# Weaving a causal attention's tail with the first expert products, and sharing PSUM banks in pairs, in a six-layer decoder block

## The diff under test

In the second attention the three pairs of banks (0 and 1, 2 and 3, 4 and 5) are shared by scores and transposed scores, each taking the pair that was claimed longest ago; the order of TensorE's step changes, and a batch is normalised in the step in which its sums were transposed. The last three steps of the third attention take in the first three row blocks' transposes and the four products of the first expert. The filler of 24 is gone. The rms factors are computed in two parts (batches 0 to 9, then 10 to 15), and batches 0 and 15 are the ones cut in pieces, not 14 and 15. At the opening of the kernel ScalarE gets an early exponential of one element, and a GpSimd fill waits for VectorE's second norm. VectorE's loop over the second attention is unrolled. The diff, cut to its core:

```diff
@@ -61,7 +61,9 @@
-XF_ORDER = [WHOLE] + list(range(WHOLE // 2)) + [WHOLE + 1] + list(range(WHOLE // 2, WHOLE))
+SPLIT = (0, B - 1)
+SOON = 10
+UP_BANK = (1, 2, 3, 0)
...
+def bank_pairs():
+
+
+    pairs, free, since, last0 = {}, [None] * 3, [0, 1, 2], 0
+
+    def claim(x, by):
+        since[x] = max(since) + 1
+        need, free[x] = free[x], by
+        return x, need
+
+    for b in range(B + 3):
+        for what, n in (("s", 0), ("t", 4), ("t", 5), ("s", 1), ("t", 0), ("t", 1), ("s", 2), ("t", 2), ("t", 3), ("s", 3)):
+            if what == "s" and on(b):
+                x, y = (0, 1) if b == 0 or (b, n) == (1, 0) else sorted(range(3), key=lambda i: since[i])[0:2]
+                pairs["s", b, n] = [claim(x, ("nb", 8 * b + 2 * n + 1)), claim(y, ("nb", 8 * b + 2 * n + 2))]
+            m = b - 2 if n > 3 else b - 1
+            if what == "t" and on(m):
+                x = min(range(1 if b >= B else 0, 3), key=lambda i: since[i])
+                pairs["t", m, n] = claim(x, ("ex", 6 * m + n + 1))
+                last0 = 6 * m + n + 1 if x == 0 else last0
+    return pairs, last0
+
+
...
@@ -668,60 +697,60 @@
             def phase_b(b, w, quarter):
                 if on(b - 2):
                     weighted(b - 2, 0, w % 2)
+                    weighted(b - 2, 1, w % 2)
                 if on(b):
                     scores_b(b, 0, w, quarter)
+                pe.wait_ge(Bs["nm"].sem, Bs["nm"].at(b - 2))
                 if on(b - 1):
                     pe.wait_ge(Bs["nb"].sem, Bs["nb"].at(8 * b))
-                    pe.wait_ge(Bs["nm"].sem, Bs["nm"].at(b - 2))
-                    if isinstance(b, int) and b < 3:
+                    if b < 3:
                         pe.wait_ge(Bs["qs"].sem, Bs["qs"].at(b + 1))
-                    T3.transpose(pb[7][0:2 * H, 0:S], b_nb[(w - 1) % 2], ident[0:S, 0:S]).then_inc(Bs["mt"].sem, 1)
+                    T3.transpose(pb[7][0:2 * H, 2 * P:2 * P + S], b_nb[(w - 1) % 2], ident[0:S, 0:S]).then_inc(Bs["mt"].sem, 1)
                 if b == 1:
                     pe.wait_ge(Bs["me"].sem, Bs["me"].at(1))
                     output_a(B - 1)
+                if on(b - 3):
+                    transposes(b_o, S, KT, pb[7]).then_inc(Bs["ot"].sem, 1)
                 if on(b - 2):
                     turned(b - 2, 4, (w - 2) % 4)
-                    weighted(b - 2, 1, w % 2)
-                if on(b - 3):
-                    pe.wait_ge(Bs["nm"].sem, Bs["nm"].at(b - 2))
-                    pe.wait_ge(Bs["me"].sem, Bs["me"].at(least(b, B)))
-                    transposes(b_o, S, KT, pb[7]).then_inc(Bs["ot"].sem, 1)
-                if on(b - 2):
                     turned(b - 2, 5, (w - 2) % 4)
-                if on(b):
-                    scores_b(b, 1, w, quarter)
                 if on(b - 3):
                     pe.wait_ge(Bs["oe"].sem, Bs["oe"].at(b - 2))
-                    if isinstance(b, int) and b == 3:
+                    pe.wait_ge(Bs["me"].sem, Bs["me"].at(min(b, B)))
+                    if b == 3:
                         pe.wait_ge(ld["wx"].sem, 16)
                     products(pb[7][0:S, 0:D], [b_oT[:, k * S:(k + 1) * S] for k in range(KT)],
                              [wx0[:, k, :] for k in range(KT)]).then_inc(Bs["wd"].sem, 1)
+                if on(b):
+                    scores_b(b, 1, w, quarter)
                 if on(b - 1):
                     turned(b - 1, 0, (w - 1) % 4)
+                    turned(b - 1, 1, (w - 1) % 4)
                 if on(b + 1):
                     queries_b(b)
                 if on(b):
                     scores_b(b, 2, w, quarter)
-                if on(b - 1):
-                    turned(b - 1, 1, (w - 1) % 4)
                 if on(b - 2):
                     weighted(b - 2, 2, w % 2)
                     weighted(b - 2, 3, w % 2)
                 if on(b - 1):
                     turned(b - 1, 2, (w - 1) % 4)
-                if on(b):
-                    scores_b(b, 3, w, quarter)
+                    turned(b - 1, 3, (w - 1) % 4)
                 if on(b - 2):
                     pe.wait_ge(Bs["ue"].sem, Bs["ue"].at(b - 1))
-                    pe.wait_ge(Bs["qs"].sem, Bs["qs"].at(least(b + 2, B)))
-                    if isinstance(b, int) and b + 1 >= B:
-                        pe.wait_ge(Bs["xu"].sem, Bs["xu"].at(b - 2))
-                        pe.wait_ge(Bs["me"].sem, Bs["me"].at(min(b, B)))
+                    pe.wait_ge(Bs["qs"].sem, Bs["qs"].at(min(b + 2, B)))
+                    pe.wait_ge(Bs["xu"].sem, Bs["xu"].at(b - 2))
+                    pe.wait_ge(Bs["me"].sem, Bs["me"].at(min(b, B)))
                     for t in range(4):
                         last = T3.transpose(pb[7][0:S, t * P:(t + 1) * P], b_u[:, t * S:(t + 1) * S], ident)
                     last.then_inc(Bs["ut"].sem, 1)
-                if on(b - 1):
-                    turned(b - 1, 3, (w - 1) % 4)
+                if on(b):
+                    scores_b(b, 3, w, quarter)
+
+            def freed(need):
+
+                if need is not None:
+                    pe.wait_ge(Bs[need[0]].sem, Bs[need[0]].at(need[1]))
 
             def scores_b(b, k, w, quarter):
...
@@ -751,12 +781,13 @@
                     pe.wait_ge(Bs["mr"].sem, Bs["mr"].at(64 * (b + 1)))
                 if n == 0 and b == 0:
                     pe.wait_ge(A["nm"].sem, A["nm"].at(2 * B))
-                pe.wait_ge(Bs["ex"].sem, Bs["ex"].at(6 * b + n))
+                x, need = PAIRS["t", b, n]
+                freed(need)
                 for i in range(2):
                     k = 2 * g + i
                     for e in range(2):
                         o = 2 * SLOT * e
-                        last = T3.matmul(pb[4 + e][0:KC, 2 * i * S:2 * (i + 1) * S], b_ctx[w][o:o + 2 * SLOT, k, c * KC:(c + 1) * KC],
+                        last = T3.matmul(pb[2 * x + e][0:KC, 2 * i * S:2 * (i + 1) * S], b_ctx[w][o:o + 2 * SLOT, k, c * KC:(c + 1) * KC],
                                          b_q[w][o:o + 2 * SLOT, k, :, :].rearrange("p g s -> p (g s)"), start=True, stop=True)
...
@@ -855,6 +886,34 @@
                                     [f_xT[q % 4][:, i, k, :] for k in range(KT)], [tern[:, k, :] for k in range(KT)])
                 last.then_inc(Fs["mm"].sem, 1)
 
+            def columns_m(i):
+
+                pe.wait_ge(G["xf"].sem, G["xf"].at(i + 1))
+                if i < 2:
+                    pe.wait_ge(W["ve"].sem, W["ve"].at(B))
+                    dst = pb[1][:, i * KT * S:(i + 1) * KT * S]
+                elif i == 2:
+                    pe.wait_ge(W["xu"].sem, W["xu"].at(B - 2))
+                    dst = pb[0]
+                else:
+                    pe.wait_ge(W["ex"].sem, W["ex"].at(2 * B))
+                    pe.wait_ge(G["xte"].sem, G["xte"].at(i - 1))
+                    dst = pb[4 + i % 2]
+                transposes(g_xf[i % 2], S, KT, dst).then_inc(G["xt"].sem, 1)
+
+            def opening(m):
+
+                if m == 0:
+                    for sem, n in (("e0", 2 + TILES), ("e1", 3), ("e2", 4), ("e3", 3)):
+                        pe.wait_ge(ld[sem].sem, ld[sem].at(16 * n))
+                    pe.wait_ge(G["xte"].sem, G["xte"].at(3))
+                if m == 1:
+                    pe.wait_ge(W["ex"].sem, W["ex"].at(2 * B - 1))
+                if m == 3:
+                    pe.wait_ge(W["xu"].sem, W["xu"].at(B - 1))
+                products(pb[UP_BANK[m]][:, 0:GN], [up0[:, k, m * P:(m + 1) * P] for k in range(KT)],
+                         [m_xfT[:, k, 0:GN] for k in range(KT)]).then_inc(M["up"].sem, 1)
+
             def attention(lo, hi, first, last_step):
                 def live(n):
...
@@ -862,6 +921,12 @@
                 for g in range(first, last_step):
                     if 3 * B <= g < 3 * B + 2:
                         turned_f(g - 3 * B)
+                    if lo == 0 and g == B:
+                        columns_m(0)
+                        columns_m(1)
+                    if lo == 0 and g == B + 1:
+                        opening(0)
+                        opening(1)
                     if live(g):
                         pe.wait_ge(W["qe"].sem, W["qe"].at(g + 1))
...
@@ -906,7 +971,7 @@
                         pe.wait_ge(W["xu"].sem, W["xu"].at(n))
                         pe.wait_ge(W["qr"].sem, W["qr"].at(min(g + 3, hi)))
                         w, width = (wo1, DO) if n < B else (wo4, D) if n < 2 * B else (wo5, D)
-                        products(pb[0][0:S, 0:width], [c_oT[:, m, :] for m in range(KT)],
+                        products(pb[7 if n == B - 1 else 0][0:S, 0:width], [c_oT[:, m, :] for m in range(KT)],
                                  [w[:, m, :] for m in range(KT)]).then_inc(W["wd"].sem, 1)
                     if live(g - 2):
                         n = g - 2
...
+                    if lo == 0 and g == B:
+                        columns_m(2)
+                    if lo == 0 and g == B + 1:
...
+                    if lo == 0 and g == B + 1:
```

(156 more changed lines are left out.)

54 lines of the change are left out of this document (19 added, 35 removed).

## The computation

```python
x = x + linear_attention(layernorm(x))        # 16 heads of 64, causal
x = x + cross_attention(layernorm(x), ctx)    # 375 context rows, 16 heads of 16
x = x + block(layernorm(x))                   # third attention, then the experts
x = x + latent_attention(layernorm(x))        # fourth attention, causal
x = x + window_attention(layernorm(x), ...)   # fifth attention
x = x + ternary_product(layernorm(x))

def block(y):                                 # y = layernorm(x)
    q, k, v = rms(y) @ wq.T, rms(y) @ wk.T, rms(y) @ wv.T      # q, k with an rms norm of each head
    y = y + softmax(causal(q @ k.T / 4)) @ v @ wo.T            # columns 64..255 only
    xf = rms(y) * n2_w                                         # 1792 rows
    w = top2_of(softmax(xf @ gate.T))                          # weights of 4 experts
    o0 = gelu(xf @ e0_up.T) @ e0_down.T
    o1 = silu(xf @ w1.T) * (xf @ w2.T) @ e1_down.T
    o2 = gelu(gelu(gelu(xf @ l1.T) @ l2.T) @ l3.T) @ l4.T
    o3 = gelu(gelu(xf @ d3.T) @ up3.T) @ e3_out.T
    return y + sum(w[i] * o[i])                                # columns 64..255 only
```

## Baseline

| | before |
|---|---|
| median of 3 runs (lowest to highest) | 1384.55 us (1383.4 to 1385.02) |
| the profiled execution's own time | 1383.37 us |
| its span in the profile | 1381.6 us |
| TensorE matmuls busy (PE) | 1315.9 us, 95% |
| VectorE busy (DVE) | 738.9 us, 53% |
| ScalarE busy (ACT) | 514.1 us, 37% |
| granted clock, mean of the span | 0.988 |
| one row maximum of the second attention, VectorE (L1657) | 936 ns, 128 of them |
| one exponential of the second attention, ScalarE (L1308) | 1008 ns, 96 of them |
| one score product of the second attention (L738) | 537 ns, 512 of them |

### Its profile

The page is one execution under the profiler, slowest core; times in us unless marked ns, Lnnn a source line. Parts: engine busy times, 40 slices in busy tenths (PEclk is TensorE's granted clock), DMA queues, the critical chain, the costliest instruction groups (busy, mean ns, idle before and its releaser), DMA issues.

```text
span 1381.6 us, 32117 instructions
## 1 busy us (share of the span) xinstructions
PE 1315.9 (95%) x12761; PEld 997.1 (72%) x12761; DVE 738.9 (53%) x1733; ACT 514.1 (37%) x1073; POOL 286.5 (21%) x381
## 2 busy tenths in 40 slices
PE   6999999998999999889998999999998999999996
PEld 5778877764666665557765899999997677777764
DVE  5666666655666665277753221111112655678886
ACT  2111111102555555346655433323332444443434
POOL 2000000102121121488834000000002000234431
PEclk9999999997999999999999999999999999999999
DMA  7212211012222220012200100000000000000001
GB/s 211 60 42 54 43 32 31 20 29 50 66 55 53 66 51 15 5 44 76 68 15 11 57 1 0 0 2 1 0 0 0 3 6 3 16 13 16 17 7 54
DMA packets 47890, 44.67 MB, mean 32 GB/s; under 512 B 14960, under 2 KB 44448, under 8 KB 47760
## 3 DMA queue, kind: packets, MB, share of 16 engines
q1 hardware_dynamic: 47760, 42.83, 12.0%
HBM read 38.95 MB, written 2.78 MB: 30 GB/s over the span
## 4 chain that ended last, share of the span: by engine, by line
PE 87%; ACT 3%; issue 3%; DVE 3%; POOL 2%; DMA 0%; SPq 0%; ACTq 0%; DVEq 0%; POOLq 0%
PE banks L280 47%; PE banks L759 7%; PE banks L738 4%; PE banks L934 3%; PE banks L876 3%; PE banks L889 3%; PE banks L929 3%; PE banks L273 2%; PE banks L870 2%; PE banks L606 2%; PE banks L775 2%; PE banks L564 2%; ACT area L1308 2%; PE banks L917 2%; ACT area L1385 1%
## 5 line engine op out<-in xcount | busy, mean ns | idle before, releaser
L1657 DVE TENSOR_REDUCE Y_room<-banks 112x2 f32<-112x750 f32 x128 | 115.4, 936 | 86.0 <-PE banks L738 86.0
L1753 DVE TENSOR_REDUCE area<-banks 112x8 f32<-112x896 f32 x96 | 100.2, 1086 | 75.3 <-PE banks L876 75.3
L1308 ACT ACTIVATE area<-banks,Y_room 125x896 f32<-125x896 f32 x96 | 96.7, 1008 | 97.1 <-PE banks L759 87.3
L1385 ACT ACTIVATE area<-banks 112x896 f32<-112x896 f32 x96 | 82.8, 914 | 121.1 <-PE banks L934 121.1
L280 PE MATMUL banks<-room,area 128*112 128x256 f32 (+1 forms) x384 | 120.5, 465 | 3.3 <-issue 2.9
L1450 ACT ACTIVATE room<-banks 128x256 f32<-128x256 f32 x126 | 48.4, 384 | 170.1 <-PE banks L280 170.1
L1900 DVE SCALAR_TENSOR_TENSOR X<-banks,area,X 128x192 f32 (+1 forms) x56 | 23.3, 418 | 165.0 <-PE banks L280 165.0
L759 PE MATMUL banks<-room,area 64*125 64x224 f32 x768 | 100.1, 379 | 7.0 <-ACT area L1308 5.7
L280 PE MATMUL banks<-area,room 128*128 128x224 f32 x512 | 102.7, 360 | 2.0 <-ACT area L1261 2.0
L280 PEld LDWEIGHTS banks<-area,room 128*128 128x128 f32 x512 | 97.1, 193 | 4.4 <-ACT area L1261 2.3
L280 PE MATMUL banks<-room,l 128*128 128x256 f32 x448 | 99.2, 379 | 0.0
(11 more groups left out here) (237 smaller groups left out, 2513.9 us busy)
## 6 DMA issues: line engine op xcount, KB each, us to landing
area<-den_scratch SPq DMA_DIRECT2D x32, 224.0 KB, 3.7
Y_room<-in_ctx SPq DMA_DIRECT2D x16, 375.0 KB
area<-in_ctxT SPq DMA_DIRECT2D x64, 93.8 KB
l<-in_l SPq DMA_DIRECT2D x2, 1024.0 KB, 5.5
room<-in_ctxT SPq DMA_DIRECT2D x16, 112.0 KB, 2.2
out<-X SPq DMA_DIRECT2D x16, 112.0 KB, 1.9
X<-in_x SPq DMA_DIRECT2D x1, 1568.0 KB, 17.0
room<-in_Wq SPq DMA_DIRECT2D x1, 1024.0 KB, 5.3
```

The lines of the kernel that those rows point to most:

```text
L1308: a_.activation(b_pT[g][:, c, :, :], banks[0:KC, 4:6, 0:QN], ACT.Exp, bias=b_bias[v][:, c:c + 1]).then_inc(Bs["ex"].sem, 1)
L1385: a_.activation(c_pT[:, i * 8 * S:(i + 1) * 8 * S].rearrange("p (j n) -> p j n", j=2), banks[0:S, 2 + 2 * i:4 + 2 * i, 0:4 * S], ACT.Exp). ...
L1657: v_.tensor_reduce(b_nb[u][:, 4 * a + k:4 * a + k + H + 1:H], banks[0:S, 2 * a:2 * a + 2, 0:SC], AX_X, ALU.max, negate=True).then_inc(Bs[" ...
L1753: v_.tensor_reduce(c_nb[:, 8 * i:8 * i + 8].rearrange("q (j n) -> q j n", j=2), banks[0:S, 2 + 2 * i:4 + 2 * i, 0:4 * S].rearrange("q j (n ...
```

## A guess before measuring

TensorE was taken to bound the kernel, 95% of the span being matmul, so only gaps, filler and slow stretches could be won. Sum: 1384.5 - 11 - 4 - 1 + 2 = 1370.5 us, between 1363 and 1380.

## Measured

Faster: a run takes 1.7% less time than it did.

The kernel takes 1359.84 us after (1358.63 to 1361.08, 4 runs) against 1384.05 us before (1383.4 to 1385.02, 4 runs): ratio 0.9825, 95% interval 0.9808 to 0.9842. That is 24.2 us less, where 14 had been forecast. The profiled execution spans 1358.1 us, 23.5 less than before.

The account below looks back on a forecast made before the run.

Parts of the forecast that it names:

- The opening: Start of the kernel: together with normalising earlier in the second attention, it may give 1 us.
- the steady steps of the second attention: Second attention's repeated middle steps: nothing to win but some joins between like products; some 2 us may be given back.
- the seam: Between third attention and experts: weaving transposes and four products into waits removes 11.7 us, 11 after ScalarE's cost.
- the second attention's start: Transposed scores waited 1.94 and 1.11 us for banks; three shared pairs remove this, perhaps slow products too: 3 to 5 us.
- The loss of 0.7 us to ScalarE's copies: Third attention's tail: fitting six copies and a Gelu into ScalarE's chain may hand back 0.7 us.
- The rival of the steady steps: Second attention: normalisation ahead of the last maxima costs about 0.9 us in 14 steps, 13 us lost; slower overall: chance 0.07.
- the earlier normalisation: Second attention: normalising a batch sooner may, together with the kernel's start, give 1 us.

## Looking back

### Why the prediction was right in its side and wrong in its size

**The main cause.** The kernel became 24.2 us faster mainly for two reasons of nearly equal size. First, the wait between the third attention and the experts is filled: TensorE's stretch from the attention's last full step to the second expert group went from 71.0 to 59.0 us, 12.0 less, and with that part alone put back the kernel took 1369.0 us, 9.2 more than 1359.8. Secondly, like products of the second attention now stand side by side, which the third pair of banks allows, and TensorE loses less at the changes between them: the step became 13.94 us in place of 14.62. The whole stage is 11.2 us shorter, and with it alone put back (order, banks, the later normalisation and VectorE's loop together) the kernel took 1370.4 us, 10.6 more. The opening gave a further 3.8 us, and 2.6 were lost again at the start of the fourth attention. The step of the prediction that failed is the one on the steady steps of the second attention: it had them 2 us longer, and they became 8.9 us shorter. By the stages of the traces that is 10.9 us of difference; the seam (1.0 us) and the opening with the second attention's tail (4.7) also came out better than forecast, the second attention's start (3.6) and the rest of the kernel (3.4) worse.

**The seam: right in its sum.** The forecast for the stretch between the third attention and the experts was 11 us, from 4.35 us of idle time, 4.70 of filler, 1.67 of waiting and 1.0 of slow products. It was 12.0: the four products and the transposes fitted in the tail, the factors of the last six batches hid behind the products of `l1`, and without any filler the granted clock of the tail was 1.00, where the stretch had 0.94 with it. The loss of 0.7 us to ScalarE's copies did not show in the sum. Term by term it was less exact: TensorE's idle time fell by 5.0 us where 4.35 + 1.67 had been put (a wait of 1.28 us still stands in the tail), the filler's 4.70 went as a whole, and the remaining busy time fell by 2.25 where 1.0 had been put for slow products.

**The second attention's start: wrong.** Rows of before showed two transposed scores waiting 1.94 and 1.11 us for one pair of banks, and a forecast of 4 us was built on removing them and perhaps the slow products behind them. The gain was 0.4 us (26.45 to 26.06), or about 1.3 if one counts that the window now holds one group more. ScalarE's exponentials end the longest waits there in both kernels; with three pairs a wait of 1.19 us stands in front of a score product. Idle time fell by 1.9 us, but the mean clock of the stretch stayed at 0.81, and products ran slowly where TensorE had been idle before.

**The steady steps: the failed step.** The prediction said that "in the steady steps there is nothing to win but some joins between like products". It named the means and put their worth at nothing; the sum even gave back 2 us there. Its reason was that TensorE's matmuls were busy for 149.18 of 150 us, which was read as a full engine. It was not: their busy time overlaps and hides that the weight loads stand still for 0.17 to 0.54 us at nearly every change of product kind there. The new order has fewer changes. Two adjacent transposed scores cost 1.71 us where two separate ones cost 2 x 0.95, which gives 0.38 us a step for the two pairs that wait for nothing. Two half weighted sums that now adjoin take 1.27 us in place of 2 x 0.70 (0.13 less), and the two kinds of transposes at the start of the step, now side by side, 0.40 in place of 0.68 (0.28 less). The middle pair, which waits, costs 0.19 more than two single groups. Together that is 0.60 of the 0.68 us by which the step became shorter. Only the joins of transposed scores were taken out in a run; the other two are priced by the trace alone. From 347.6 to 531.6 us this made 8.9 us (183.95 to 175.06). With the three pairs of transposed scores pulled apart in TensorE's order and nothing else changed, the step was 14.59 us and the kernel took 1368.3 us, 8.4 more than 1359.8; of the 0.65 us lost, 0.38 is the price of two joins and 0.26 belongs to the middle pair, where a new wait of 0.37 us came in, so that run does not price the third join alone. A first way of pulling them apart, which also moved the transposes of the attention's output behind a transposed score, took 1376.5 us, with a wait of 0.81 us for the DMA of the maxima in each step, and separates nothing.

What the third pair of banks does is to make this order possible. With the same order and the banks fixed as before the kernel took 1444.3 us, in a single run: the second of each pair waits 1.1 us for ScalarE's exponential and the step is 18.4 us. So the order without sharing makes the kernel 84 us slower than the one with it, and together they give 11.2; sharing in the old order was not run.

The Trainium skill, "TensorEngine Tiling (Array Packing)", under Key Properties, says that changing the tiling mode drains TensorE. The trace agrees as far as shapes tell the mode: products on 64 rows, on 18 rows, on 128 rows and with 17 output columns follow each other here, and the weight load idles at the change (0.28, 0.54, 0.18 us) but only 0.09 us between two groups on 64 rows. In the first expert group, where products on 128 rows and transposes on 112 rows alternate, it does not idle (0.04 us), though the kind of product changes there too. That the mode is the cause is not shown by a run that changes it alone.

**The rival of the steady steps: small.** The prediction's strongest way to a slower kernel was that the normalisation ahead of the last maxima would cost 0.9 us in each step. The waits seen there are 0.11 to 0.15 us ahead of the middle pair (for the DMA of the maxima) and 0.22 to 0.27 within it (for a row maximum on VectorE), about 0.4 us a step, already contained in the 13.94.

**The opening: mis-sized.** The kernel's first 37 us were put, with the earlier normalisation, at 1 us. They gave 3.8. VectorE's norm of 112x256 took 3.32 us beside GpSimd's fills and 0.41 ahead of them, and everything waited for it: the first transposes start at 7.84 us and not at 10.51. A table load of ScalarE, 1.28 us, stood between those transposes and the first projections and is now done while x is on its way; TensorE's wait there fell from 1.97 to 0.63 us. With the early exponential and the fill's wait taken out the kernel took 1364.6 us (1362.3 to 1366.9), 4.8 more by the medians; the two were not separated by a run. Nor was the earlier normalisation. It does not show as a shorter wait in the second attention's tail: that is 1.9 us shorter, but holds 24 matmuls of a weighted sum less, and TensorE's idle time in it grew from 4.0 to 5.1 us. The Trainium skill, "SBUF — State Buffer", section "SBUF: two separate sides", describes the port pair that VectorE and GpSimd share as an exclusive lock, under which one fully blocks. The norm fits it in the main: it starts 0.08 us behind a fill of 2.60 us, and 3.32 us are the rest of that fill, its own 0.41 and 0.39 more, in which further small fills run.

**Given back, and not forecast: 2.6 us.** Batch 0 is one of the two that are now cut in pieces, and it is also the first batch of the fourth attention, where its pieces have to be added (0.36 us on VectorE) ahead of its norm. TensorE's wait there grew from 0.66 to 1.05 us, and the clock of the stretch fell: 0.80 and 0.72 in its two windows (6 and 8 us) where it had been 1.00, a group of 1.06 us taking 1.91. With the seam put back, and batches 14 and 15 cut as before, the wait was 0.66 us and the group took 1.06. All the others have batch 0 cut: with the second attention put back, the opening put back, the pairs pulled apart in either way or the banks fixed, the wait was 1.04 to 1.05 us and the group took 1.67 to 1.92. That the wait of 0.4 us more is what lets the clock fall fits all of them, but a longer filler there was not tried.

### What to carry to other kernels

A TensorE that is "busy" for 99% of a window may still be losing time: look at the weight loads' row and sum what stands before each group, by the kind of the group ahead. If small products of several shapes alternate (here 18, 64 and 125 rows), put like ones side by side, and find the buffers for it first; without them the same order took 84 us more. When a batch is moved to the front or the back of a stage, ask which later stage begins with it.

### What the runs showed of the hardware that was not expected

- In the second attention the weight load's idle time at a change of product kind depends on the group ahead: 0.54 us behind scores of 375 columns on 18 rows, 0.34 behind 256 columns on 128 rows, 0.28 behind 224 columns on 64 rows, 0.14 to 0.18 behind 112 to 128 columns; between like groups 0.09. Between the experts' products of 256 columns on 128 rows and transposes on 112 rows it is 0.04.
- Dropping 24 filler products left the clock at 1.00 when real products filled the stretch, and before, with the filler, it was 0.94: behind the filler came a wait of 1.08 us and then slow products (2.04 us in place of 1.04; 1.87 with the seam put back).
- One wait that grew by 0.4 us went with a loss of 2.6 us from the second expert group to the end; the other 2.3 us went with the lower clock at the fourth attention's start.
